# Two more warm-up matmuls on TensorE at the start of an eight-core graph and attention kernel

## What was changed

The number of warm-up matmuls ahead of `xt:0` goes from 7 to 9. The warm-up matmuls named in TensorE's list stay as they are.

```diff
@@ -28,7 +28,7 @@
 FULL_SCORES = ()
 
 
-WARMING = 7
+WARMING = 9
 
 
 
```

## The computation

```python
h = x                                        # three gated graph steps
for _ in range(3):
    a  = adj @ h;  av = concat([a, a])
    z  = sigmoid(av @ w3.T + h @ u3.T + biases)
    r  = sigmoid(av @ w4.T + h @ u3.T + biases)
    hv = tanh(av @ w5.T + (r * h) @ u5.T + biases)
    h  = (1 - z) * h + z * hv
x = layernorm(x + h)
q, k, v = x @ Wq + bq, x @ Wk + bk, x @ Wv + bv      # 8 heads of 32
s = q @ k.T / sqrt(32) + (1 - adj) * -1e9
x = layernorm(x + (softmax(s) @ v) @ Wo + bo)
```

## The kernel as it stood

| | before |
|---|---|
| time, median of 3 runs (lowest to highest) | 185.62 us (185.55 to 185.71) |
| the profiled execution: time of its own | none recorded |
| span of its slowest core, core 1 | 183.7 us |
| spans of cores 0, 2, 3, 4, 5, 6, 7 | 181.9, 181.0, 181.6, 181.7, 182.1, 181.9, 181.9 us |
| PE busy on core 1, share of the span | 174.7 us, 95% |
| DVE, ACT, POOL busy | 141.0, 115.4, 17.1 us |
| mean granted clock, core 1 and the range of all | 0.992, 0.991 to 0.996 |
| PE's share of the chain that ended last | 90% |

### Profiler output for the unedited kernel

How to read it: one execution, slowest core, us unless ns; L and a number is a source line. 1 busy time by engine, 2 the same in 40 slices (tenths; PEclk the granted TensorE clock), 3 DMA queues, 4 the chain that set the end, 5 groups by cost and what they waited for, 6 DMA issues and landing times.

```text
span 183.7 us, 4243 instructions; the slowest of 8 cores (181.0 to 183.7 us)
## 1 busy us (share of the span) xinstructions
PE 174.7 (95%) x1608; PEld 163.9 (89%) x1608; DVE 141.0 (77%) x381; ACT 115.4 (63%) x308; POOL 17.1 (9%) x30
## 2 busy tenths in 40 slices
PE   7899999999999999999999999999999999979980
PEld 6899999999999999999999899899989989756750
DVE  1559769448475589789688568689999999998994
ACT  2534975436542866239528759949657958899910
POOL 1000000000000000110000510001220020511232
PEclk9999999999999999999999999999999999999996
DMA  5995000541000000000000000000000000000012
GB/s 127 278 269 187 0 0 4 158 158 32 2 0 0 4 0 4 0 0 0 4 0 4 0 2 4 2 0 4 29 29 4 2 0 4 29 4 2 30 44 73
DMA packets 4820, 6.83 MB, mean 37 GB/s; under 512 B 576, under 2 KB 3392, under 8 KB 4800
## 3 DMA queue, kind: packets, MB, share of 16 engines
q1 hardware_dynamic: 4656, 6.30, 11.5%
q10 hardware_dynamic: 144, 0.26, 0.5%
HBM read 5.51 MB, written 1.05 MB: 36 GB/s over the span
## 4 chain that ended last, share of the span: by engine, by line
PE 90%; DVE 4%; DMA 2%; issue 1%; POOL 0%; POOLq 0%; DVEq 0%
PE gate_bank L410 65%; PE gate_bank L611 7%; PE gate_bank L636 4%; PE gate_bank L600 4%; PE gate_bank L527 3%; DMA x<-x 2%; PE gate_bank L658 1%; PE gate_bank L545 1%; PE gate_bank L673 1%; PE gate_bank L647 1%; PE gate_bank L620 1%; DVE r_tanh L1009 1%; PE gate_bank L433 1%; PE gate_bank L663 1%; DVE hT L317 1%
## 5 line engine op out<-in xcount | busy, mean ns | idle before, releaser
L410 PE MATMUL gate_bank<-aT_parts,w_hi 128*128 128x256 f32 x288 | 50.6, 284 | 0.0
L410 PEld LDWEIGHTS gate_bank<-aT_parts,w_hi 128*128 128x128 f32 x288 | 40.6, 189 | 0.2
L410 PE MATMUL gate_bank<-aT_parts,w_lo 128*128 128x256 f32 x144 | 28.4, 280 | 0.0
L410 PEld LDWEIGHTS gate_bank<-aT_parts,w_lo 128*128 128x128 f32 x144 | 22.0, 189 | 0.0
L784 ACT ACTIVATE r_tanh<-r_tanh,stat 128x256 f32<-128x256 f32 x32 | 16.0, 502 | 5.1 <-DVE stat L1009 5.1
L707 ACT ACTIVATE r_tanh<-gate_bank,bias_r 128x256 f32<-128x256 f32 x24 | 10.1, 473 | 12.6 <-PE gate_bank L410 12.6
L410 PE MATMUL gate_bank<-rhT_parts,u_hi 128*128 128x256 f32 x96 | 17.5, 284 | 0.0
L784 ACT ACTIVATE z_tanh<-z_tanh,stat 128x256 f32<-128x256 f32 x32 | 15.9, 502 | 0.0
L1009 DVE CUSTOM_DVE_ANT_0 r_tanh<-gate_bank,mask 128x256 f32<-128x256 f32 x32 | 12.2, 417 | 2.9 <-PE gate_bank L600 2.8
L410 PEld LDWEIGHTS gate_bank<-rhT_parts,u_hi 128*128 128x128 f32 x96 | 13.8, 189 | 0.0
L707 ACT ACTIVATE gate_bank<-gate_bank,bias_v 128x256 f32<-128x256 f32 x24 | 9.7, 445 | 6.3 <-PE gate_bank L410 6.0
(11 more groups left out here) (152 smaller groups left out, 452.1 us busy)
## 6 DMA issues: line engine op xcount, KB each, us to landing
x<-x SPq DMA_DIRECT2D x4, 256.0 KB, 8.0
out<-x SPq DMA_DIRECT2D x8, 128.0 KB, 1.7
spare_a<-w4T SPq DMA_DIRECT2D x1, 512.0 KB, 7.1
spare_b<-w3T SPq DMA_DIRECT2D x1, 512.0 KB, 8.2
spare_a<-w5T SPq DMA_DIRECT2D x1, 512.0 KB, 9.4
hT<-xT SPq DMA_DIRECT2D x2, 256.0 KB, 9.7
spare_b<-u3T ACTq DMA_DIRECT2D x1, 256.0 KB, 3.3
stage<-adjT SPq DMA_DIRECT2D x1, 256.0 KB, 5.4
```

What stands on the lines that cost most here:

```text
L410: last = nc.tensor.matmul(psum, left_at(left[l], c), right_at(right[r], c), start=(start and n == 0), stop=(stop and n == wanted[-1]), ski ...
```

## Timing with the edit

Run time went down by 0.58%.

| | before | after |
|---|---|---|
| time, median of 9 runs each | 185.71 us | 184.34 us |
| ratio of after to before | | 0.9942, 95% interval 0.9923 to 0.9961 |
| the profiled execution: time of its own | none recorded | 184.14 us |
| span of its slowest core | 183.7 us (core 1) | 182.3 us (cores 2, 5, 6) |
| PE busy on the slowest core | 174.7 us | 173.0 us |

By the ratio the kernel is 0.58% faster, 1.08 us of 185.7, and its interval allows 0.7 to 1.4 us; the two medians lie 1.37 us apart.

The account below looks back on a forecast made before the run. TensorE was taken as the bound from x's arrival, the chain being 90% PE. Core 1 regaining 1.3 to 1.5 us, less turn slips, put the slowest core near 182.5, 1.2 us less; forecast 184.5 us, range 183.9 to 185.8.

Parts of the forecast that it names:

- the slowest core is slow because its clock rose late: TensorE at the start: core 1's four 256-column products took 1.20 us at 1.2 GHz, core 7's 0.72 at 2.4 GHz.
- a loss at the start reaches the end nearly whole: From start to kernel end: 1.51 us of clock plus x 0.45 us later makes 1.96; the spans differ by 1.8.
- closing the gap lets the clock rise sooner: Before the turn: unbroken warm-up lets the clock rise soon after it, and core 1 regains 1.3 to 1.5 us.
- The terms for single cores: Core 1: turn slips about 0.1 us, 1.3 to 1.5 regained, span near 182.4; core 7 about 182.4, core 5 at most 182.6.
- the sum: Per-core reckoning of turn slip against clock time regained: core 1's span near 182.4 us, core 7's from 181.9 to about 182.4.
- The slowest core: Longest span over all cores: would stand near 182.5 us, 1.2 us less than before.
- the forecast push: Turn delayed by four added passes, 0.96 us at the low clock, warm-up ending near 5.37; pushed turn adds 0.1 to 0.5 us.
- The contrast of core 1 (gap 0.88 us) with core 7 (0.42 us): Idle before the turn: core 7, with the shorter gap, needed 7.11 us to the first w4 product, core 1 8.62.
- The way to a slower kernel: Late rise hangs on when the core starts, not the gap; about 185.9 us; chance of slower by over 0.2%: 0.13.

## Looking back

### Why the prediction was right, and where its steps missed

Forecast were 184.5 us and a slowest core of 182.5 us; measured 184.34 us and 182.3 us, a gain of 1.08 us by the ratio of the runs (0.7 to 1.4 by its interval) where 1.1 was forecast. The mechanism was right in the main; that the forecast for the slowest core came out within 0.2 us is partly luck, as shown below.

The main cause of the measured outcome: before, seven warm-up matmuls ended at 4.41 us, x came up to 1 us later, and a core whose TensorE was still at 1.2 GHz when this gap began could stay there until about 10 us. In 31 runs of the kernel before that were measured beside the experiments, 31 of 248 core spans were 183.0 us or more (such a core is called late), spread so that 21 of the 31 runs had at least one, and the slowest core sets the time. With nine matmuls it was 0 of 144. The mean span of all cores did not move (182.0 us in the kernel before, 182.0 to 182.1 with nine), while the longest span fell: side by side from 183.24 to 182.47 us on average, and the mean time with it from 185.08 to 184.27 us, 0.8 us by these means. The change makes no average core faster; it cuts off the tail that the maximum over eight cores picks.

Point by point, where the turn is the four transposes of x, TensorE's first real work, and a pass is one of the two records that a warm-up matmul leaves in the trace:

- That the slowest core is slow because its clock rose late: right. Core 1 took 8.62 us from the turn to the first product with w4; at full speed this takes 6.6 us, and on that core with nine matmuls it did.
- That a loss at the start reaches the end nearly whole: right. From the first product with w4 to the end, every core of every profile taken needs 169.7 to 170.3 us.
- That closing the gap lets the clock rise sooner: right, and shown from both sides. Five matmuls instead of seven, with gaps up to 1.92 us, took 186.52 us, with 31 of 48 spans late. Seven matmuls started 1.17 us later, so that they reached up to the turn, took 184.70 us with no late core of 40. Seven with the turn held back by a wait, so that it came when nine let it come but with the gap kept, took 185.77 us, worse than the kernel before by 0.4% (interval 0.04 to 0.76%), with 33 of 80 spans late against 18 of 136.
- The terms for single cores were mis-sized. For core 1 the sum let the turn slip by 0.1 us and won back 1.3 to 1.5; the turn did not slip, and the first product with w4 came 2.02 us earlier (13.91 to 11.89), of which 1.7 us reached the span. The 1.5 was core 1's 8.62 us less core 7's 7.11, but core 7 was not at full speed throughout either, which takes 6.6 (its transposes took 1.08 us against 0.63 at full speed). For core 7 the sum pushed the turn to 5.35 us and the span to 182.4; they were 4.70 and 181.5. In both the sum had all 18 passes run at the low clock, while on these two cores the clock rose inside them (18 passes in 4.06 and 3.80 us instead of 4.21).
- The slowest core came out right, though not by the cores that were summed. Cores 2, 5 and 6 share the 182.3 us. On core 2 the turn went from 4.53 to 5.06 us, as the forecast push has it, and 0.50 us more went to a clock that now rose behind the turn (7.10 us from there to the first product with w4, before 6.60); its span went from 181.0 to 182.3. Core 6's turn slipped alike, from 4.56 to 5.06 us, and its span went from 181.9 to 182.3. Core 5 is there since its x came at 5.91 us, and ran at full speed from the turn on. That these three meet near the 182.4 to 182.6 that the sum gave for cores 1, 7 and 5 is partly luck.
- The contrast of core 1 (gap 0.88 us) with core 7 (0.42 us) was read as if the length of the gap decided alone. Core 0 of the same profile had a gap of 1.00 us and full speed at once (four transposes in 0.63 us). Its 14 passes took 3.36 us, as on core 1, so its clock rose at the very end of them or inside the gap. Which core is caught low changes from run to run, and no run here sets it.
- The way to a slower kernel, that the late rise depends on the moment at which a core starts, was half true. Which core is late does change from run to run (core 5, 6, 5, 2 with 3, and 7 in five runs of the kernel before in a row); but none was late once the gap was closed.

The Trainium skill, page "TensorE: Matmul & The Clock Gate", section "What's actually happening", says that the window by which the clock is set is free-running and is not restarted by the kernel, so the point of the rise varies, by 500 ns either way. The trace agrees that it varies: among the eight cores with nine matmuls, 18 equal passes took between 3.66 and 4.21 us, and the rise fell inside the warm-up on some cores and behind the turn on others. The spread is wider here than the page has it: on core 5 the rise came before 4.7 us, and on core 6, which had no gap, only at about 7 us, for its six passes behind the turn, from 5.91 us on, still took 1.42 us against 0.83 at full speed.

### What to carry to other kernels

Warm-up matmuls should reach up to the first real work: a gap of 1 us that begins while TensorE is still at the low level can put off the rise of the clock and cost about 2 us. Try a few counts around the arrival of the first operand, for too few and too many both cost: five took 186.52 us (about 0.6 of it for a reason that is open), seven 185.2 to 185.7, nine 184.3, thirteen 185.37. In a kernel on many cores look at the spread of the spans over several runs before anything else; a loss of 1 to 2 us that hits one core in eight is paid in two runs of three.

### What the runs showed of the hardware that was not expected

- The granted clock does not show the low level at the start: it reads 1.00 in the first 10 us of core 1 in the kernel before, while four products of 256 columns took 1.20 us there and 0.72 us later. Only durations of equal groups show it.
- Once up, the clock outlived idle gaps of 1.19 us (core 5 after the change, whose 18 passes took 3.66 us and whose transposes then took 0.63 us) and 1.28 us (core 0 with the turn held back by a wait, 14 passes in 3.19 us). The lines of core 5:

```profile
1.06 3.66 PE L673 MATMUL gate_bank<-mask 128*128 128x128 f32 x18 [1.06 <-DVE mask L849]
5.91 0.63 PE L433 MATMUL gate_bank<-ident,x 128*128 128x128 f32 x4 [1.19 <-DMA x<-x]
```

- The clock can rise where TensorE has just stopped or stands idle: cores 0 and 4 of the kernel before went into gaps of 1.00 and 0.41 us with 14 passes in 3.36 and 3.35 us, all at the low level as far as these times tell, and came out with four transposes in 0.63 us.
- x, the first load issued, at 0.74 us on every core, let the turn start at 4.33 us on one core (with five warm-up matmuls) and not before 5.91 us on another (with nine). With such a spread no number of warm-up matmuls fits every core.
